# The output projection's bias as a thirteenth product in each row tile, in place of 32 GpSimd additions

## The chip, the cores and the metric

The kernel runs on one core of a Trainium2 chip. The metric is the device time of one execution in microseconds (us); smaller is better. The engines are named as in the profile: PE is TensorE (matrix products), PEld its weight loads, DVE is VectorE, ACT is ScalarE, POOL is GpSimd, SP is SyncE, which issues most transfers.

## What is computed

A gated cross-attention block with a mixture-of-experts layer behind it, on x of 8 x 512 x 512 and a context of 8 x 512 x 384, all float32:

```python
q, k, v = layernorm(x) @ Wq + bq, ctx @ Wk + bk, ctx @ Wv + bv      # 16 heads of 32
a = softmax(clip(q @ k.T * scale)) @ v
x1 = x + tanh(g_xattn) * (a @ Wo + bo)                              # the step that the change touches
probs = softmax(layernorm(x1) @ router_w.T)                         # top 1 of 8 experts, with a capacity
out = x1 + tanh(g_ffn) * p * expert(layernorm(x1))                  # gelu(x @ w1 + b1) @ w2 + b2
```

## The kernel before

Everything up to the router's logits is one block, `attention`; `routing` and `experts` follow, each begun when all engines have finished the one before. `attention` is written as steps. Each engine runs the same loop over a step number `s`, and in each step does what is due: a score tile (PE, L553), its row maximum (DVE, `row_max`, L772), a transposed score tile 22 steps later (PE, L564), its exponential (ACT, L681), a clip of four such tiles on GpSimd (`clip`, L422), the weighing with v and the row sums (PE, L578 and L581). Between them lie the "fills": projections, transposes and the like, each of which fills one PSUM bank on PE and is read by ACT or DVE. A table written out by hand (`PLAN`, `ENDING`, `later`) says in which steps the parts of each fill run. An engine takes its instructions strictly in this order.

`BASE` is the step at which the scores of the eighth and last batch begin. The output projection of all eight batches is done at the end of the block, from `BASE + 47` on, 16 steps for each batch b: fills `("y", t, b)` for the row tiles t = 0 to 3, in steps `BASE + 16*b + 47 + 4*t + k`, k = 0 to 2. Each part k is four products of 128 x 128 by 128 x 512: the low part of the attention output with the high part of Wo, high with low, high with high. For the first two or three batches these steps still carry scores or exponentials of batch 8.

Around each batch, in steps counted from `q = s - BASE - 16*b`:

- SP: `load_att(b)` at 32 reads the attention output back from memory into `raw`; `load_residual(b)` at 39 (earlier or later for the first three) reads x into one of four buffers `res`; `store_x1(b)` at 64. In one step `load_att` comes before `load_residual` before `store_x1`, by batch.
- DVE: `blend(b, g)` (L791, a predicated copy) at 39 to 42; `split_low(b, g)` (L796, raw minus its high part, two inputs from SBUF) at 42 to 45; the reading of y, tile t, into `res` (L739) one step after the fill's last part; `row_stats` (L800) at 51, 55, 59 and 63; `row_sums` at 64, `row_deviation` at 66 (L72 to L78), `row_normalise` (L820) at 67 to 70.
- ACT: `split_high(b, g)` (L664) at 40 to 43.
- POOL: `add_bias(b, t)` (L427) at 46 to 49, which adds the bias row, already multiplied by the gate, to tile t of `res`; `row_deviation(b)` at 65.

With a distance of 16 steps, `split_low(b, 3)` at q = 45 lies before the reading of `y(b-1, 3)` in DVE's order, and PE begins `y(b, 0)` only when `split_low(b, 3)` has ended (`att_low`).

The bias row itself is made once, at `BASE + 44`: PE multiplies the value bias with Wo, DVE adds bo (L731) and multiplies by the gate (L734). The reading of y is then

```python
dve.wait_ge(biased, T * b + n + 1)
dve.wait_ge(fill_full, i + 1)
dve.scalar_tensor_tensor(out=res[b % 4][:, n, :], in0=bank[:], scalar=gate[:, 0:1], in1=res[b % 4][:, n, :],
                         op0=ALU.mult, op1=ALU.add).then_inc(fill_low, 1)
```

Of the kernel before, what the change touches and what calls it, by code (L numbers as in the profile page):

```python
# [80 lines left out]
def attention(nc, keep, early, Wo, x, ctx_in, Wq, bq, Wk, bk, Wv, attn_dram, rows_dram):  # L81
# [83 lines left out]
    with ExitStack() as ctx:  # L165
# [50 lines left out]
        ptmp = sb("ptmp", [P, T])  # L216
        prs = sb("prs", [P, T])
        padrow = sb("padrow", [1, W])
        att_free = sb("att_free", [P, CT, S])
        laid = lambda name, over: nc.alloc_sbuf_tensor_at(name, [P, CT, S], F32, offset=offset[over])  # L220
        res = [laid(f"res{i}", over) for i, over in enumerate(("wk", "cT", "qs0", "ks1"))]
# [56 lines left out]
        att_high = sem("att_high")  # L278
        att_low = sem("att_low")
        res_in = [sem(f"res_in{i}") for i in range(4)]  # L280
        biased = sem("biased")
        stored = [sem(f"stored{i}") for i in range(4)]
        pstats_done = sem("pstats_done")
        paggr_done = sem("paggr_done")
# [129 lines left out]
        @block.gpsimd  # L414
        def _(pool):
            def deviation(b):
                pool.wait_ge(aggr_done, (b + 1) * T)
                pool_rsqrt(pool, keep, rsqrt_done, b * 2, mv[:, :, 1], r0[:])

            def clip(n):  # L420
                pool.wait_ge(exp_done, (n + 1) * HG)
                pool.tensor_scalar(prob[n % QUADS][:], prob[n % QUADS][:], 1.0, EXP_FLOOR, ALU.min, ALU.max).then_inc(clipped, 1)  # L422

            def add_bias(b, t):
                pool.wait_ge(res_in[b % 4], 16 * (b // 4 + 1))
                pool.wait_ge(bias_set, 1)
                pool.tensor_tensor(res[b % 4][:, t, :], res[b % 4][:, t, :], bo_b[:], ALU.add).then_inc(biased, 1)  # L427

            def row_deviation(b):
                pool.wait_ge(paggr_done, (b + 1) * T)  # L430
                pool.wait_ge(pnewton, 4 * b)
                pool_rsqrt(pool, keep, prsqrt_done, 2 * b, pmv[:, :, 1], pr0[:])

            pool.memset(padrow[:], 0.0).then_inc(pad_made, 1)
            pool.memset(rwT[:], 0.0).then_inc(rwT_cleared, 1)
            pool.wait_ge(pad_made, 1)
            pool.wait_ge(rwT_cleared, 1)
            pool.dma_start(rows_dram[N:N + 1, :], padrow[:]).then_inc(pad_out, 16)
            for i in range(SLOTS):
                pool.memset(f32(ks[i][R3:R3 + 1, :, :]), -1.0).then_inc(minus_made, 1)  # L440
            pool.wait_ge(minus_made, SLOTS)
            pool.wait_ge(keep["made"], MADE)
            deviation(0)
            for s in range(LAST):
                if s % BT == 16 and s // BT + 1 < B:
                    deviation(s // BT + 1)
                u = s - TURN
                if 0 <= u < TILES and u % HG == HG - 1:
                    clip(u // HG)
                for b in range(B):  # L450
                    if 0 <= s - BASE - 16 * b - 46 < T:
                        add_bias(b, s - BASE - 16 * b - 46)
                    if s == BASE + 16 * b + 65:
                        row_deviation(b)
            pool.wait_ge(pad_out, 16)

        @block.tensor
        def _(pe):
            def fill(i, part, parts):
# [28 lines left out]
                elif kind == "v":  # L488
                    half, t0 = HALVES[n]
                    cols = slice(half * C // 2, (half + 1) * C // 2)  # L490
                    if n == 0 and part == 0:
                        pe.wait_ge(fill_low, lows(place["c", CKT - 1, b]))
                    if n == 0 and b == 0:
                        pe.wait_ge(w_low, 4)
                    for j in range(part * 2 // parts, (part + 1) * 2 // parts):
                        keys = slice((t0 + j) * P, (t0 + j + 1) * P)
                        for k, (c_, w) in enumerate(((cTl, wvh), (cTh, wvl), (cTh, wvh))):
                            for c in range(CKT):
                                last = pe.matmul(bank[:, j * C // 2:(j + 1) * C // 2], c_[:, c, keys], w[:, c, cols],
                                                 start=(k == 0 and c == 0), stop=(k == 2 and c == CKT - 1))  # L500
                elif kind == "m":
                    pe.wait_ge(top_done, (n + 1) * GT)
                    last = pe.transpose(bank[0:GT, 0:P], top[n % 2][:], ident[:])
                elif kind == "mean":
                    pe.wait_ge(csum_kept, B)
                    for k, w in enumerate((wvl, wvh)):
                        for c in range(CKT):
                            last = pe.matmul(bank[:, part * B:(part + 1) * B], f32(w[:, c, part * P:(part + 1) * P]), csums[:, c, :],
                                             start=(k == 0 and c == 0), stop=(k == 1 and c == CKT - 1))
                elif kind == "bias":  # L510
                    pe.wait_ge(w_in, 80)
                    pe.wait_ge(wo_in, 16)
                    last = pe.matmul(bank[:], bvT[:, part:part + 1].to_broadcast([P, P]), wo[:, part, :],
                                     start=(part == 0), stop=(part == parts - 1))
                elif kind == "rw":
                    pe.wait_ge(w_in, 80)
                    for c in range(CT):
                        last = pe.transpose(bank[:, c * E:(c + 1) * E], rw[:, c * P:(c + 1) * P], ident[0:E, 0:E])
                elif kind == "nan":
                    pe.wait_ge(nan_s, 1)  # L520
                    last = pe.matmul(bank[:, 0:1], ones[:], nan_row[:], start=True, stop=True)
                elif kind == "y":
                    if n == 0 and part == 0:
                        pe.wait_ge(wo_low, CT)
                        pe.wait_ge(att_low, CT * (b + 1))
                    a, w = ((low_part, woh), (high_part, wol), (high_part, woh))[part]
                    for g in range(CT):
                        last = pe.matmul(bank[:], a[b % 2][:, g, n * P:(n + 1) * P], w[:, g, :],
                                         start=(part == 0 and g == 0), stop=(part == 2 and g == CT - 1))
                elif kind == "t":  # L530
                    pe.wait_ge(pxn_done, T * (b + 1))
                    for t in range(T):
                        last = pe.transpose(bank[:, t * P:(t + 1) * P], pxn[b % 2][:, t, n * P:(n + 1) * P], ident[:])
                elif kind == "logits":
                    pe.wait_ge(fill_high, highs(place["t", CT - 1, b]))
                    for c in range(CT):
                        last = pe.matmul(bank[c * STRIP:(c + 1) * STRIP, :], rwT[:, c, :], pxT[:, c, :], start=True, stop=True)
                else:
                    pe.wait_ge(pick_made, 1)
                    pe.wait_ge(fill_high, highs(place["logits", 0, b]))  # L540
                    for t in range(T):
                        last = pe.matmul(bank[:, t * E:(t + 1) * E], lT[:, t * P:(t + 1) * P], pick[:, 0:E], start=True, stop=True)
# [154 lines left out]
        def _(dve):  # L697
# [20 lines left out]
            def low(i):  # L718
# [10 lines left out]
                if kind == "bias":  # L729
                    dve.wait_ge(fill_full, i + 1)  # L730
                    dve.tensor_tensor(bo_b[:], bank[:], bo_b[:], ALU.add).then_inc(fill_low, 1)  # L731
                    dve.wait_ge(fill_low, lows(i))
                    dve.wait_ge(gate_done, 1)
                    dve.tensor_scalar(bo_b[:], bo_b[:], gate[:, 0:1], None, ALU.mult).then_inc(bias_set, 1)  # L734
                    return
                if kind == "y":
                    dve.wait_ge(biased, T * b + n + 1)
                    dve.wait_ge(fill_full, i + 1)
                    dve.scalar_tensor_tensor(out=res[b % 4][:, n, :], in0=bank[:], scalar=gate[:, 0:1], in1=res[b % 4][:, n, :],  # L739
                                             op0=ALU.mult, op1=ALU.add).then_inc(fill_low, 1)  # L740
                    return
# [704 lines left out]
def program(nc, x, ctx_768, g_xattn, g_ffn, Wq, bq, Wk, bk, Wv, bv, Wo, bo, router_w, w1, b1, w2, b2, out):  # L1446
# [8 lines left out]
    with ExitStack() as ctx:  # L1455
        def sb(name, shape, dt=F32):
# [14 lines left out]
        }  # L1471

        early_ctx = ctx.enter_context(ExitStack())
        early = {name: early_ctx.enter_context(nc.sbuf_tensor(name, shape, F32)) for name, shape in (
            ("wo", [P, CT, C]), ("bvT", [P, CT]), ("bo_b", [P, C]), ("gate", [P, 1]), ("rw", [E, C]))}
        early["w_in"] = ctx.enter_context(nc.semaphore("b_w_in"))
        made = keep["made"] = ctx.enter_context(nc.semaphore("made"))
        keep["passed"] = ctx.enter_context(nc.semaphore("passed"))
# [44 lines left out]
```

## Time and profile before

| | us |
|---|---|
| three runs | 2013.71, 2018.46, 2019.57 (median 2018.46) |
| the profiled execution | 2014.18 |
| its span, first to last instruction | 2012.4 |
| PE busy | 1820.5 (90%) |
| DVE busy | 1187.5 (59%) |
| ACT busy | 752.2 (37%) |
| POOL busy | 470.8 (23%) |

The change touches the stretch from about 844 us to 1034 us of the span, one tenth of it. The shares of the whole span therefore say little; the stretch has to be read by itself. In the rows further down a timeline line has the start, the duration, the engine, the line of the kernel, the operation, and behind "[" how long the engine had been idle before and what ended that. Instructions of the same kind that follow each other stand as one row with their count, and since they are pipelined their duration is that from the first start to the last end.

### The profile page before, as it was taken

The numbers are of one execution on the slowest core, as the hardware profiler recorded it, in microseconds if no ns is written. First come the engines' busy times: TensorE is split into PE (matmuls) and PEld (weight loads), VectorE is DVE, ScalarE is ACT, GpSimd is POOL, SyncE is SP. The second block draws the span as 40 slices with busy tenths as digits, with TensorE's granted clock in tenths as the row PEclk, the third lists the DMA queues.
The fourth block names the chain that finished last, engine by engine and source line by source line (L and its number), as shares of the span: only waits on it lengthen the run. The fifth ranks groups of instructions, "written<-read, shape, count | busy, mean of one in ns | idle before, by whom it ended". The sixth has DMA issues, their size and how long they took to land. (4 is left out here: it accounts for less than half of the span.)

```text
span 2012.4 us, 27424 instructions
## 1 busy us (share of the span) xinstructions
PE 1820.5 (90%) x10350; PEld 1367.1 (68%) x10350; DVE 1187.5 (59%) x2092; ACT 752.2 (37%) x1422; POOL 470.8 (23%) x312
## 2 busy tenths in 40 slices
PE   3899999999999999998854999999999999988997
PEld 3555555555555556555644988888888988887996
DVE  3667676766666665788862545553554636565421
ACT  2244444444444443442311433432333324243320
POOL 1133332323332322345311203021121203031001
PEclk9899999999999999999975999999999999989998
DMA  6444444454545433524516633323241424233200
GB/s 204 127 132 137 132 137 132 132 137 127 142 126 138 121 102 91 161 95 148 172 43 143 199 132 105 124 82 102 87 140 65 141 74 132 102 118 102 84 22 31
DMA packets 144254, 237.49 MB, mean 118 GB/s; under 512 B 33095, under 2 KB 37703, under 8 KB 144080
## 3 DMA queue, kind: packets, MB, share of 16 engines
q1 hardware_dynamic: 136400, 214.36, 35.2%
q0 software_dynamic: 7712, 21.09, 3.2%
q8 instruction: 108, 1.77, 0.4%
q14 instruction: 34, 0.28, 0.0%
HBM read 176.35 MB, written 71.63 MB: 123 GB/s over the span
## 5 line engine op out<-in xcount | busy, mean ns | idle before, releaser
L772 DVE TENSOR_REDUCE top<-score_bank 128x1 f32<-128x512 f32 x512 | 348.0, 687 | 271.6 <-PE score_bank L553 271.2
L681 ACT ACTIVATE prob<-turn_bank 128x512 f32<-128x512 f32 x512 | 301.5, 597 | 402.2 <-PE turn_bank L564 401.2
L422 POOL TENSOR_SCALAR prob<-prob 128x2048 f32<-128x2048 f32 x128 | 243.4, 1901 | 570.4 <-ACT prob L681 570.4
L1322 ACT ACTIVATE gel<-up_bank,b1s 128x384 f32<-128x384 f32 x256 | 149.1, 582 | 488.3 <-PE up_bank L1216 466.7
L553 PE MATMUL score_bank<-ks,qs 96*128 96x512 f32 x512 | 232.2, 455 | 37.2 <-DVE top L772 22.2
L1414 DVE CAST hh<-gel 128x768 fp32r<-128x768 f32 x128 | 71.9, 561 | 308.3 <-ACT gel L1322 307.4
L1216 PE MATMUL up_bank<-gTh,w1l 128*128 128x256 f32 (+1 forms) x1024 | 188.9, 308 | 43.3 <-issue 31.5
L553 PEld LDWEIGHTS score_bank<-ks,qs 96*128 96x128 f32 x512 | 98.4, 192 | 173.6 <-issue 103.1
L564 PE MATMUL turn_bank<-qs,ks 97*128 97x512 f32 x512 | 207.0, 404 | 1.3 <-DMA qs<-shift_dram 1.2
L1216 PEld LDWEIGHTS up_bank<-gTh,w1l 128*128 128x128 f32 x1024 | 159.6, 196 | 49.0 <-issue 34.0
L1172 POOL DMA_INDIRECT out<-res,idx_s x48 | 47.5, 991 | 593.2 <-DVE res L1400 588.1
L1216 PE MATMUL up_bank<-gTl,w1h 128*128 128x256 f32 (+1 forms) x1024 | 186.2, 305 | 0.0
L1216 PE MATMUL up_bank<-gTh,w1h 128*128 128x256 f32 (+1 forms) x1024 | 184.9, 303 | 0.0
L1233 PE MATMUL ey_bank<-w2h,hl 128*128 128x512 f32 x576 | 160.0, 399 | 0.0
L1216 PEld LDWEIGHTS up_bank<-gTl,w1h 128*128 128x128 f32 x1024 | 158.5, 196 | 0.0
L1233 PE MATMUL ey_bank<-w2l,hh 128*128 128x512 f32 x576 | 157.6, 395 | 0.0
L1233 PE MATMUL ey_bank<-w2h,hh 128*128 128x512 f32 x576 | 157.6, 395 | 0.0
L1216 PEld LDWEIGHTS up_bank<-gTh,w1h 128*128 128x128 f32 x1024 | 157.1, 194 | 0.0
L1166 POOL DMA_INDIRECT xg<-rows_dram,idx_g x48 | 100.4, 2091 | 225.9 <-DVE res L1393 158.9
L578 PE MATMUL att_bank<-prob,v 128*32 128x512 f32 x1024 | 142.7, 631 | 0.0
L581 PE MATMUL sum_bank<-prob,ones 128*32 128x512 f32 x1024 | 137.8, 611 | 0.0
L1233 PEld LDWEIGHTS ey_bank<-w2h,hh 128*128 128x128 f32 x576 | 108.0, 187 | 26.4
(219 smaller groups left out, 2556.9 us busy)
## 6 DMA issues: line engine op xcount, KB each, us to landing
w1s<-in_L_ffn_w SPq DMA_DIRECT2D x32, 1024.0 KB, 5.0
w2s<-in_L_ffn_w SPq DMA_DIRECT2D x32, 1024.0 KB, 5.2
qs<-parts_q SPq DMA_DIRECT2D x96, 256.0 KB, 4.0
ks<-parts_k SPq DMA_DIRECT2D x96, 256.0 KB, 4.7
xn<-in_x SPq DMA_DIRECT2D x8, 1024.0 KB, 6.3
parts_q<-qh SPq DMA_DIRECT2D x32, 256.0 KB, 2.1
parts_q<-ql SPq DMA_DIRECT2D x32, 256.0 KB, 2.4
parts_k<-kh SPq DMA_DIRECT2D x32, 256.0 KB, 2.6
```

Source lines behind the costliest of these rows:

```text
L422: pool.tensor_scalar(prob[n % QUADS][:], prob[n % QUADS][:], 1.0, EXP_FLOOR, ALU.min, ALU.max).then_inc(clipped, 1)
L553: pe.matmul(score_bank[s % 2][:], qs[g % SLOTS][0:R3, j, t * P:(t + 1) * P], ks[g % SLOTS][0:R3, j, :], start=True, stop=True).then_inc(sc ...
L564: pe.matmul(turn_bank[u % 2][:], ks[g % SLOTS][0:R3 + 1, j, k * P:(k + 1) * P], qs[g % SLOTS][0:R3 + 1, j, :], start=True, stop=True).then ...
L578: pe.matmul(att_bank[j * D:(j + 1) * D, :], v[:, k, h * D:(h + 1) * D], prob[n % QUADS][:, j, :], start=(k == 0), stop=(k == T - 1))
L581: last = pe.matmul(sum_bank[j * D:(j + 1) * D, :], ones[:, 0:D], prob[n % QUADS][:, j, :], start=(k == 0), stop=(k == T - 1))
L681: act.activation(prob[n % QUADS][:, j, :], turn_bank[u % 2][:], ACT.Exp).then_inc(exp_done, 1)
L772: dve.tensor_reduce(top[g % 2][:, n:n + 1], score_bank[s % 2][:], AX_X, ALU.max).then_inc(top_done, 1)
L1166: pool.indirect_dma_start(xg[:, k, :], None, rows_dram, bass.IndirectOffsetOnAxis(ap=idx_g[:, k:k + 1], axis=0), bounds_check=N, oob_is_er ...
L1216: last = pe.matmul(up_bank[n % 2][:, 0:width], w[:, k, f * P:(f + 1) * P], t[:, k, half * HALF:half * HALF + width], start=(i == 0 and k = ...
L1233: last = pe.matmul(y_bank[k][:], h[:, f, k * P:(k + 1) * P], w[:, f, :], start=(c == 0 and i == 0 and f == 0), stop=(c == CH - 1 and i == ...
L1322: act.activation(gel[f % 2][:, half * HALF:(half + 1) * HALF], up_bank[n % 2][:, 0:HALF], ACT.Gelu, bias=b1s[:, c * FT + f:c * FT + f + 1] ...
L1414: dve.tensor_copy(hh[s][:, f, :], gel[f % 2][:]).then_inc(hh_done, 1)
```

## The change

The bias row is no longer multiplied by the gate. DVE makes a tile `bias_rows` from it, in the place of `wo` (whose last reader is `wo_low`): the row rounded to fp32r in partitions 0 to 63, and what the rounding left in partitions 64 to 127. A second tile, `share`, is 128 x 128 and holds 2/128 everywhere. The product of the two adds high plus low, that is the bias, to every row of the bank. It is appended as a thirteenth product to each of the 32 y tiles. GpSimd's 32 additions go, with the semaphore `biased`; DVE waits for the residual's transfer itself, once a batch.

```diff
+        share = sb("share", [P, P], F32R)
+        bias_rows = nc.alloc_sbuf_tensor_at("bias_rows", [P, C], F32R, offset=early["wo_offset"])
...
-            def add_bias(b, t):
-                pool.wait_ge(res_in[b % 4], 16 * (b // 4 + 1))
-                pool.wait_ge(bias_set, 1)
-                pool.tensor_tensor(res[b % 4][:, t, :], res[b % 4][:, t, :], bo_b[:], ALU.add).then_inc(biased, 1)
...
             pool.memset(padrow[:], 0.0).then_inc(pad_made, 1)
+            pool.memset(f32(share[:]), 2.0 / P).then_inc(share_made, 1)
             pool.memset(rwT[:], 0.0).then_inc(rwT_cleared, 1)
...
                 for b in range(B):
-                    if 0 <= s - BASE - 16 * b - 46 < T:
-                        add_bias(b, s - BASE - 16 * b - 46)
                     if s == BASE + 16 * b + 65:
                         row_deviation(b)
...
                     for g in range(CT):
                         last = pe.matmul(bank[:], a[b % 2][:, g, n * P:(n + 1) * P], w[:, g, :],
-                                         start=(part == 0 and g == 0), stop=(part == 2 and g == CT - 1))
+                                         start=(part == 0 and g == 0), stop=False)
+                    if part == 2:
+                        if n == 0 and b == 0:
+                            pe.wait_ge(share_made, 1)
+                            pe.wait_ge(bias_set, 2)
+                        last = pe.matmul(bank[:], share[:], bias_rows[:], start=False, stop=True)
...
                     dve.wait_ge(fill_low, lows(i))
-                    dve.wait_ge(gate_done, 1)
-                    dve.tensor_scalar(bo_b[:], bo_b[:], gate[:, 0:1], None, ALU.mult).then_inc(bias_set, 1)
+                    dve.wait_ge(wo_low, CT)
+                    dve.tensor_copy(bias_rows[:], bo_b[:]).then_inc(bias_set, 1)
+                    dve.wait_ge(bias_set, 1)
+                    low_rows = slice(P // 2, P)
+                    dve.tensor_tensor(bias_rows[low_rows, :], bo_b[low_rows, :], f32(bias_rows[low_rows, :]),
+                                      ALU.subtract).then_inc(bias_set, 1)
                     return
                 if kind == "y":
-                    dve.wait_ge(biased, T * b + n + 1)
+                    if n == 0:
+                        dve.wait_ge(res_in[b % 4], 16 * (b // 4 + 1))
+                    if n == 0 and b == 0:
+                        dve.wait_ge(gate_done, 1)
                     dve.wait_ge(fill_full, i + 1)
```

## Rows read from the trace of the kernel before

**Rows 1.** Waits of PE from 840 to 1040 us: total, times, longest

```profile
PE score_bank L553 <- DVE top L772: 6.7, 2, 3.8
PE proj_bank L528 <- DVE ks L796: 4.9, 2, 2.7
PE score_bank L528 <- DVE xTl L796: 4.5, 2, 2.7
PE proj_bank L528 <- DVE xTl L796: 3.2, 1, 3.2
PE proj_bank L528 <- DVE res L739: 1.8, 1, 1.8
```

**Rows 2.** Timeline around the first y tile of the fifth batch, three engines

```profile
945.74 5.44 POOL L427 TENSOR_TENSOR res<-res,bo_b 128x512 f32<-128x512 f32 x3 [7.38 <-DMA res<-in_x]
947.18 4.55 DVE L796 TENSOR_TENSOR xTl<-xn,xTh 128x512 fp32r<-128x512 f32 x3
948.06 1.06 PE L537 MATMUL score_bank<-pxT,rwT 128*32 128x512 f32 x8
951.65 0.74 DVE L739 SCALAR_TENSOR_TENSOR res<-proj_bank,gate,res 128x512 f32<-128x512 f32 x1
951.88 1.16 PE L528 MATMUL score_bank<-wqh,xTl 128*128 128x512 f32 x4 [2.75 <-DVE xTl L796]
```

**Rows 3.** Timeline of DVE: three splits while POOL is idle

```profile
932.05 1.88 DVE L796 TENSOR_TENSOR ks<-att_free,qs 128x512 fp32r<-128x512 f32 x3
```

**Rows 4.** L796 alone, third to eighth batch: stretch; length, DVE busy (count), PE clock, DMA share

```profile
903.56:908.60 5.04, 5.03 (x3) 1.00 0.15 54
927.30:934.00 6.70, 3.63 (x4) 1.00 0.10 39
945.90:951.80 5.90, 5.24 (x4) 1.00 0.00 0
965.20:970.00 4.80, 4.13 (x4) 1.00 0.00 0
984.40:989.10 4.70, 4.13 (x4) 1.00 0.01 2
1001.30:1007.10 5.80, 5.21 (x4) 1.00 0.00 0
```

**Rows 5.** Timeline: a clip and a split together in the second batch, and the third

```profile
872.98 1.90 POOL L422 TENSOR_SCALAR prob<-prob 128x2048 f32<-128x2048 f32 x1 [4.37 <-ACT prob L681]
873.27 2.14 DVE L796 TENSOR_TENSOR ks<-att_free,qs 128x512 fp32r<-128x512 f32 x1
902.82 1.90 POOL L422 TENSOR_SCALAR prob<-prob 128x2048 f32<-128x2048 f32 x1 [3.32 <-ACT prob L681]
908.74 1.20 PE L528 MATMUL proj_bank<-wqh,xTl 128*128 128x512 f32 x4 [3.19 <-DVE xTl L796]
```

**Rows 6.** Timeline of PE: two parts of a y tile, one behind the other

```profile
1011.89 1.09 PE L528 MATMUL score_bank<-wql,qs 128*128 128x512 f32 x4
1012.82 1.10 PE L528 MATMUL score_bank<-wqh,qs 128*128 128x512 f32 x4
```

**Rows 7.** All engines by stretch: length, busy of PE, PEld, DVE, ACT, POOL; PE clock; DMA share

```profile
909.76:913.64 3.88, 3.88 (x11) 3.05 (x10) 0.60 (x5) 1.19 (x2) 0.42 (x1) 0.56 0.89 273
970.61:975.05 4.44, 4.44 (x12) 3.48 (x13) 1.05 (x5) 0.00 (x0) 2.48 (x3) 0.62 0.86 255
989.24:993.68 4.44, 4.44 (x23) 3.72 (x24) 2.85 (x9) 0.93 (x2) 2.48 (x3) 1.00 0.69 213
```

**Rows 8.** Timeline: the gate's product on the bias row, and the first y tile's last part

```profile
844.27 0.49 DVE L734 TENSOR_SCALAR bo_b<-bo_b,gate 128x512 f32<-128x512 f32 x1
851.82 1.18 PE L528 MATMUL proj_bank<-wqh,xTh 128*128 128x512 f32 x4
```

**Rows 9.** Timeline: SP's two loads, and what follows on them on DVE and POOL

```profile
990.24 0.45 SPq L355 DMA_DIRECT2D att_free<-attn_dram  x1
998.01 1.97 DVE L791 COPY_PREDICATED att_free<-nan_mask,meanv 128x512 f32<-128x512 int32 x3
1001.74 4.78 POOL L427 TENSOR_TENSOR res<-res,bo_b 128x512 f32<-128x512 f32 x3 [8.21 <-DMA res<-in_x]
```

**Rows 10.** Line L796 in 840 to 1040 us: min/median/max ns of one; and one blend (timeline)

```profile
L796 DVE TENSOR_TENSOR xTl<-xn,xTh x15: 677/1204/2403, 840.6 to 988.4; 128x512 fp32r<-128x512 f32 x15
963.96 1.37 DVE L791 COPY_PREDICATED att_free<-nan_mask,meanv 128x512 f32<-128x512 int32 x1
```

More of the change, by code:

```diff
@@ L280, in attention @@
         res_in = [sem(f"res_in{i}") for i in range(4)]
-        biased = sem("biased")
+        share_made = sem("share_made")
         stored = [sem(f"stored{i}") for i in range(4)]
@@ L1473, in program @@
         early_ctx = ctx.enter_context(ExitStack())
+        wo_offset = nc.sbuf_base
         early = {name: early_ctx.enter_context(nc.sbuf_tensor(name, shape, F32)) for name, shape in (
             ("wo", [P, CT, C]), ("bvT", [P, CT]), ("bo_b", [P, C]), ("gate", [P, 1]), ("rw", [E, C]))}
+        early["wo_offset"] = wo_offset
         early["w_in"] = ctx.enter_context(nc.semaphore("b_w_in"))
```

## The prediction

> **What bounds the kernel now.** The change acts only in the last fifth of the attention block, so I read the waits of PE there first. They are few, and they have one shape [rows 1]. Six of them stand in front of the first y tile of a batch, the third to the eighth, and all wait for DVE: five for a split (L796), one for the reading of the batch before (L739), which stands behind the splits in DVE's order. They are 3.2, 2.2, 2.75, 1.8, 1.75 and 2.7 us long (the rows give totals and longest ones; the fifth batch's 2.75 is in [rows 2]), together 14.4 us. Between them PE runs without a gap worth naming. The other wait, 6.7 us in two pieces, stands in front of score tiles, before any batch's y but the first.
>
> Then the timeline around one such wait, to see why DVE is late [rows 2]. POOL begins its three additions to the residual at 945.74 and ends them at 951.18. DVE has three splits in the same time, and they take 4.55 us. PE ends the logits' products at 949.12 and stands until the last split is over. Three splits while POOL is idle take 1.88 us [rows 3]. The reader is to see that PE waits for DVE, and that DVE is slow where POOL adds. The splits of the six batches by themselves [rows 4] take 5.03, 3.63, 5.24, 4.13, 4.13 and 5.21 us; clean, three take 1.88 and four 1.88 + 0.68 = 2.56 us (0.68 is the shortest in [rows 10]). The transfers' share is 0.00 in three of these stretches, so it isn't they that stretch the splits.
>
> **Part 1, the additions go.** The excess of the splits is 3.15, 1.07, 2.68, 1.57, 1.57 and 2.65 us. Blends that lie beside an addition lose as well: one takes 1.37 us [rows 10] where three take 1.97 [rows 9], that is 0.66 each. I add 0.4 for the fourth batch, 0.6 for the sixth and 0.2 for the seventh. In the third batch part of the excess isn't the additions': a clip is on POOL from 902.82 to 904.72 [rows 5]. A split that met a clip in the second batch ended 0.53 us behind it (872.98 + 1.90 against 873.27 + 2.14). By that the third batch's first split ends at 905.25 with or without the additions, about 1.05 us late, and they answer for 2.1. PE gets back the smaller of wait and excess: 2.1, 1.5, 2.7, 1.8, 1.75 and 2.65, together 12.5 us. About 1.1 and 0.7 us of wait stay in the third and fourth batch.
>
> The Trainium skill says in "GPSIMD Engine Reference", Key points, that GpSimd shares its SBUF interfaces with VectorE, and that contention arises with DVE instructions in a two-port mode or with two SBUF inputs. This trace agrees for the splits, which have two SBUF inputs; the reading of y, with one input from PSUM, takes 0.74 us in [rows 2] beside a clean neighbourhood. By that rule all of the clip's collisions stay, since the clips stay.
>
> What comes next when the wait is gone? PE's own stream: its period for a batch becomes its work. DVE's order then has some 14 to 15 us of work in a period of 16 to 17, so PE bounds, and DVE's readings follow it.
>
> **Part 2, the thirteenth product.** 32 products of 128 x 128 by 128 x 512 are added, and nothing hides them once PE bounds. Two parts of four products begin 0.93 us apart [rows 6], so one costs 0.2325 us and 32 cost 7.4 us. The weight load of `share` lies beside the product before, as those of all others do. From below: what lies ahead of a wait that DVE still sets costs nothing, about three products, 0.7 us. From above: products at the low clock (0.56 and 0.62 of full in [rows 7]) take nearly twice as long; eight such would add 1.9 us. I take 7.4.
>
> The Trainium skill gives 131 ns as the sustained spacing of matmuls with 512 columns ("TensorE: Matmul & The Clock Gate", Back-to-back issue gap); by it the 32 would cost 4.2 us and the result would be 3.2 us lower. No row here shows such a spacing.
>
> **Part 3, the clock.** After the waits of the third and sixth batch PE's granted clock falls from the 2.4 GHz level towards the 1.2 GHz level: mean 0.56 in 3.88 us and 0.62 in 4.44 us; after that of the seventh it stays at 1.00 in a stretch of equal length [rows 7]. At mean 0.56 and 0.62 the stretches hold 1.7 us each more than at 1.00 (3.88 x 0.44, 4.44 x 0.38); I count 1.5, as not all of it is streaming. A fall that a wait brought goes with the wait. The sixth batch's wait goes wholly, the third's by two thirds: I take 1.5 and half of 1.5, together 2.2 us; the ends are 0 and 3.
>
> **Part 4, the bias row.** DVE loses a multiplication of 0.49 us [rows 8] and gets a copy and a subtraction on half the partitions. Neither form is in the trace; the nearest are that multiplication and a split, 0.49 to 0.68 each, so DVE does 0.5 to 0.9 us more, once, near 844. In the same place three additions go that stretch one split by half a microsecond. Its first reader is the first y tile's last part, at 851.82, seven microseconds later [rows 8]. I take 0, with 0.9 as the upper end if row maxima behind it come late. `share` is one memset ahead of POOL's first work, while POOL waits for DVE anyway: 0.
>
> **Part 5, the residual's wait moves to DVE.** Behind it on DVE stand all readings and the next batch's splits. In the eighth batch the load lands when POOL begins, 1001.74 [rows 9], and DVE reads the first y tile more than 8 us later. It is hidden; without that cover it would cost what the load is late. POOL's `row_deviation` no longer stands behind three additions: 0, it waits for DVE.
>
> **The sum.** -12.5 + 7.4 - 2.2 = -7.3 us. Against the profiled execution, 2014.18, that is 2006.9. The profiled one lies 4.3 us under the median of 2018.46; the four executions (three runs and the profiled) have a mean of 2016.5. I apply the sum to that mean: 2009.2 us.
>
> **Rivals.**
> - *The splits are stretched by something that stays* (DVE's own order, ACT's high parts that each split waits for). Then the waits stand, and PE pays 7.4 us in full: 2016.5 + 7.4 = 2023.9, slower. It decides where less than 7.4 of the 12.5 us come back, six tenths. Against it: the clean three of [rows 3] stand in the same order with the same ACT work. For it: only one such clean group of three is in the rows. 7%.
> - *The transfer of the attention output takes the wait's place.* It is issued at 990.24, and the blends begin 7.8 us later [rows 9], just when it may have landed. The loop is: load, blends and splits, reading of y, store, next load. With the excess gone it is 7.8 + 7.1 (blend to reading, 9.7 less 2.65) + 0.5 = 15.4 us, against PE's 18.0 - 2.7 + 0.9 = 16.2. PE bounds by 0.8 us. If loads take a microsecond or two longer in the shorter period, some 6 us are lost again over six batches: 2015, within 0.3%. 13%.
> - *The clock falls as often, or in other places.* Without Part 3 the sum is -5.1, at 2011.4; with two or three more falls of 1.5 us it is near -1, at 2015. 15%, nearly all within 0.3%.
> - *The change doesn't do what it says*, a product that takes two or four times as long as its neighbours because of its tile's kind: +7.4 or more on top, 2016 to 2030. All 512-column products in the y rows have one duration, so 2%.
> - *More comes back*: both falls, and the third and fourth batch's remaining waits by another alignment with the clips: -12.5 - 1.8 - 3 + 7.4 = -9.9, at 2006.6. 10%.
>
> The forecast has the other 53%.
>
> **How the numbers follow.** A measurement of this kernel can tell about 0.3%, 6 us. The forecast of -7.3 is close to that bound: with 0.4 of its 0.53 I put it beyond, as well as the 10% of more and a part of the clock's case, together 0.55. Within 0.3% are 0.13 of the forecast, the loads, and most of the clock's case: 0.36. Slower is 0.09. The range takes in the forecast's own, 2004 to 2014 with its ends for clock and products and the scatter of the runs, and reaches up to the loads' and the clock's cases, not to the slower ones: 2003 to 2018.
>
> **What would show each step.** POOL has no L427, and L796 in the six stretches falls to about 1.9 and 2.6 us except beside clips (Part 1). PE's waits for L796 and L739 fall from 14.4 to about 2 us. Each y tile's last part has five products at a spacing of 0.23 us (Part 2). The granted clock near the sixth batch's first tile stays at 1.00 (Part 3). DVE shows no wait for the residual's load (Part 5). The prediction is wrong if the splits stay at 4 us and more, or if a new wait stands at the blends.

## The result: 17.8 us faster, more than the range had

| | before | after |
|---|---|---|
| median (us) | 2016.82 (4 runs, 2013.71 to 2019.57) | 1998.98 (4 runs, 1997.61 to 2000.70) |
| ratio | | 0.9912 (0.9894 to 0.9931) |
| profiled execution, its span (us) | 2014.18, 2012.4 | 2000.70, 1998.7 |

Forecast were 2009.2 us and a range from 2003 to 2018. The sign was right and the size too small by more than half. PE's waits after, from 838 to 1018 us (total, times, longest), are these; those of 3.2, 4.9, 4.5 and 1.8 us in [rows 1] have become one of 0.7.

```profile
PE score_bank L554 <- DVE top L780: 5.6, 3, 2.6
PE proj_bank L538 <- ACT pxT L616: 0.9, 1, 0.9
PE score_bank L538 <- ACT pxT L616: 0.9, 1, 0.9
PE proj_bank L543 <- ACT sumT L621: 0.8, 1, 0.8
PE proj_bank L524 <- DVE xTl L804: 0.7, 1, 0.7
PE score_bank L534 <- DVE pxn L828: 0.6, 1, 0.6
```

The splits (L796, now L804) alone, in stretches that answer to those of [rows 4]: length, DVE busy (count), PE's granted clock, DMA share. Four take 2.56 us, three 1.88, as the clean ones of [rows 3]. The first row is that of the third batch, where a clip is still beside them.

```profile
900.18:903.80 3.62, 3.57 (x3) 1.00 0.19 72
924.40:926.40 2.00, 1.88 (x3) 1.00 0.35 131
938.90:942.00 3.10, 2.56 (x4) 1.00 0.00 0
955.70:958.90 3.20, 2.55 (x4) 1.00 0.02 5
```

To see where the time went I cut the stage at DVE's reading of each batch's first y tile. Before, then after; columns: stretch, length, busy of PE, PEld, DVE, ACT and POOL with counts, PE's clock, DMA share, GB/s.

```profile
854.63:887.22 32.59, 29.71 (x150) 16.81 (x142) 26.15 (x42) 11.65 (x20) 14.27 (x8) 0.90 0.31 105
887.22:913.91 26.69, 23.50 (x120) 14.17 (x112) 22.18 (x35) 10.93 (x19) 13.81 (x11) 0.94 0.30 94
937.22:955.01 17.79, 15.04 (x82) 11.60 (x82) 16.11 (x31) 5.27 (x10) 7.90 (x7) 1.00 0.53 178
955.01:975.33 20.32, 18.51 (x99) 14.62 (x97) 15.78 (x31) 6.66 (x13) 8.33 (x7) 0.92 0.56 183
975.33:992.38 17.05, 15.25 (x82) 11.67 (x81) 15.04 (x31) 5.38 (x10) 6.83 (x6) 1.00 0.42 155
```

```profile
852.30:883.94 31.64, 28.99 (x150) 17.01 (x146) 25.33 (x41) 11.65 (x20) 8.06 (x4) 0.95 0.32 106
883.94:907.74 23.80, 23.13 (x124) 13.76 (x116) 18.44 (x36) 11.04 (x19) 7.93 (x7) 1.00 0.28 96
929.87:945.80 15.93, 15.93 (x86) 12.34 (x86) 13.31 (x30) 5.27 (x10) 1.21 (x2) 1.00 0.62 204
945.80:963.52 17.72, 17.72 (x103) 14.11 (x101) 13.30 (x31) 6.54 (x13) 1.21 (x2) 1.00 0.57 189
963.52:979.46 15.94, 15.94 (x87) 12.39 (x85) 13.33 (x31) 5.32 (x10) 1.21 (x2) 1.00 0.51 182
```

From the fourth batch on PE is busy for the whole period after; before, it was not, and DVE had 1.7 to 2.8 us more to do. Up to the eighth batch the clock has no fall left except in the first stretch. In the last period, from the eighth batch's reading to the start of the routing, it still falls (0.97 after, 1.00 before; 0.93 and 0.89 in second traces).

A period from the first batch's reading to the second's is called "1 to 2", and so on; "8 to routing" is the last. All experiments are read by these periods, since most of them repeat to some hundredths of a microsecond from trace to trace where the clock doesn't differ. The whole time doesn't: in the traces of this study the first y tile is read anywhere from 850.7 to 861.3 us, and what follows on the routing's start takes 972.7 to 978.5 us with the same work.

| us | 1 to 2 | 2 to 3 | 3 to 4 | 4 to 5 | 5 to 6 | 6 to 7 | 7 to 8 | 8 to routing |
|---|---|---|---|---|---|---|---|---|
| before | 32.59 | 26.69 | 23.31 | 17.79 | 20.32 | 17.05 | 17.98 | 23.81 |
| before, second trace | 32.33 | 26.66 | 23.31 | 17.79 | 20.11 | 17.05 | 19.14 | 25.99 |
| after | 31.64 | 23.80 | 22.13 | 15.93 | 17.72 | 15.94 | 15.94 | 24.84 |
| after, second trace | 30.19 | 23.78 | 22.13 | 15.94 | 17.71 | 15.94 | 15.95 | 25.61 |
| no product | 31.24 | 23.00 | 21.43 | 15.02 | 16.79 | 15.25 | 15.25 | 24.90 |
| no product, second trace | 32.58 | 23.01 | 21.43 | 15.01 | 16.79 | 15.25 | 15.25 | 26.23 |
| two products | 29.84 | 24.45 | 22.97 | 16.87 | 18.61 | 16.87 | 16.85 | 28.35 |
| product and unread additions | 29.80 | 25.62 | 23.04 | 17.56 | 18.49 | 17.05 | 17.91 | 27.67 |
| the same, second trace | 29.79 | 25.59 | 23.88 | 17.59 | 18.19 | 17.04 | 17.91 | 27.69 |
| product and unread scalings | 30.07 | 24.49 | 22.23 | 16.46 | 17.69 | 16.35 | 16.62 | 26.61 |
| additions held back, no product | 32.40 | 23.34 | 23.22 | 16.98 | 17.57 | 16.37 | 16.98 | 25.58 |
| splits of the first three batches one step later | 29.98 | 24.73 | 22.14 | 15.93 | 17.71 | 15.93 | 15.96 | 27.64 |
| half and half | 29.90 | 23.34 | 21.68 | 15.69 | 17.25 | 15.50 | 15.50 | 25.28 |

### The profile page after: what moved, and what is told of

It is laid out like the page before. It is cut to its first block and busy times, and to the rows that moved or that the text cites. A ratio compares the mean times of both kernels' runs of the same rounds, so it can differ in the third digit from the quotient of the medians.

```text
span 1998.7 us, 27403 instructions
## 1 busy us (share of the span) xinstructions
PE 1820.1 (91%) x10382; PEld 1368.8 (68%) x10382; DVE 1168.8 (58%) x2093; ACT 751.5 (38%) x1422; POOL 419.2 (21%) x281
## 5 line engine op out<-in xcount | busy, mean ns | idle before, releaser
L1241 PEld LDWEIGHTS ey_bank<-w2l,hh 128*128 128x128 f32 x576 | 108.0, 187 | 26.4
```

Of the source, the lines that this page charges most:

```text
L1241: last = pe.matmul(y_bank[k][:], h[:, f, k * P:(k + 1) * P], w[:, f, :], start=(c == 0 and i == 0 and f == 0), stop=(c == CH - 1 and i == ...
```

## The experiments

**The additions or the wait for them: `idle_adds`.** The changed kernel gets the additions back, to a scratch tile, and no other engine waits for them.

```diff
+            def idle_add(b, t):
+                pool.wait_ge(res_in[b % 4], 16 * (b // 4 + 1))
+                pool.wait_ge(bias_set, 1)
+                pool.wait_ge(scratched, T * b + t)
+                pool.tensor_tensor(scratch[:], bo_b[:], bo_b[:], ALU.add).then_inc(scratched, 1)
```

> The changed kernel with its products, and beside them 32 GpSimd additions of the same shape at the old place and behind the old waits, whose result goes to a scratch tile nobody reads. No engine waits for them. Theory A (the additions cost time by stretching DVE's splits): PE's waits of 2 to 3 us in front of the first y tiles come back, 12 to 18 us slower than the changed kernel, 2011 to 2017, since the waits absorb part of the products. Rival C (it was the wait of DVE for the additions, or the longer POOL queue, that cost): within 3 us of the changed kernel, about 1999.

Measured: 2010.97 us, ratio 0.9990 (0.9971 to 1.0010), that is the kernel before. In the fifth batch's timeline the pattern of [rows 2] is back:

```profile
943.76 1.28 POOL L432 TENSOR_TENSOR scratch<-bo_b 128x512 f32<-128x512 f32 x1 [0.17 <-POOL scratch L432]
944.07 2.97 DVE L814 TENSOR_TENSOR xTl<-xn,xTh 128x512 fp32r<-128x512 f32 x2
945.21 1.28 POOL L432 TENSOR_TENSOR scratch<-bo_b 128x512 f32<-128x512 f32 x1 [0.17 <-POOL scratch L432]
947.18 1.17 PE L534 MATMUL score_bank<-wqh,xTl 128*128 128x512 f32 x4 [1.60 <-DVE xTl L814]
```

Two splits take 2.97 us where clean ones take 1.3, though they share no data with the additions. The part of rival C that is a wait for the result falls: the splits are stretched with nobody waiting. POOL's queue is as long again here, so its length is not excluded by this run; `late_adds` below has the same 32 additions in POOL's queue and unstretched splits. The periods 4 to 5, 6 to 7 and 7 to 8 are those of before within 0.23 us, although this kernel has four products more in each: they fill time in which PE waited. The waits in front of the first y tiles are together 8.5 us (2.6, 2.5, 2.5 and 0.9), against 14.4 before.

A second trace:

> The changed kernel with 32 unread additions beside its products, for a second trace. Theory A: batches four to eight take 17.6, 18.5, 17.1 and 17.9 us again. Theory G: the clock between the first and second batch's reading is 1.00 again, as the product is there; theory E: as likely below.

Measured: 2012.30 us, a single run. Its periods repeat the first trace's within 0.03 us except 3 to 4, 0.8 longer, and 5 to 6, 0.3 shorter. The clock is at 1.00 between the first and second batch again.

**The product's price: `no_product` and `two_products`.**

```diff
                                          start=(part == 0 and g == 0), stop=False)
...
-                        last = pe.matmul(bank[:], share[:], bias_rows[:], start=False, stop=True)
```

> The changed kernel without the thirteenth product in each y tile; the bias row is still made but not used, so x1 lacks the bias. Theory A (PE bounds the stage and each product costs its spacing): 32 x 0.2325 = 7.4 us faster than the changed kernel, at about 1991.6, PE's waits in the stage stay under 2 us. Theory B (DVE or the loads are the next bound right behind PE): under 3 us faster, 1996 to 1999, and PE gets new waits for L804 or for the loaded tiles.

Its whole time is 2020.56 us. It can't be compared: without the bias the router chooses otherwise, and the part from routing to the end takes 998.9 us in place of 978.5. The stage can. From the fourth to the eighth batch's reading it takes 62.31 us against 65.53 with the product: 3.22 us for 16 products, 0.20 each. PE's waits for splits are 1.3 us, under the 2 us of theory A. Here too PE is busy for a whole period (columns as above):

```profile
964.44:979.69 15.25, 15.25 (x82) 11.67 (x81) 13.32 (x31) 5.31 (x10) 1.21 (x2) 1.00 0.54 183
```

```diff
+                        last = pe.matmul(bank[:], share[:], bias_rows[:], start=False, stop=False)
                         last = pe.matmul(bank[:], share[:], bias_rows[:], start=False, stop=True)
```

> The changed kernel with the thirteenth product issued twice, with half the share each. Theory A: another 7.4 us, at about 2006.4, and no new wait. If the products were partly hidden (DVE or the loads close to binding): 3 to 6 us.

Measured: 2001.19 us, ratio 0.9951 (0.9937 to 0.9965), 0.39 and 0.35 points above the changed kernel's 0.9912 and 0.9916, 7 to 8 us. The stretch of 16 takes 69.20 us, 3.67 more, 0.229 each: the spacing of [rows 6]. So the second product costs its full spacing, and of the first 16 about two are hidden (16 x 0.2325 is 3.72, 3.22 was paid). They are hidden in the periods 6 to 7 and 7 to 8, where four products cost 0.69 us and not 0.92. Without the product PE stands there for 0.23 us behind eight transposes and begins the next y product 0.14 us after a split has ended (976.40, 976.54); after, it begins 0.14 us after one as well (975.95, 976.09), with no stand. One product each time fills a wait that DVE sets, which the prediction had as its lower bound.

**Only the overlap: `late_adds`.** The kernel before, with the additions held until the splits are done.

```diff
+                pool.wait_ge(att_low, CT * (b + 1))
                 pool.tensor_tensor(res[b % 4][:, t, :], res[b % 4][:, t, :], bo_b[:], ALU.add).then_inc(biased, 1)
...
-                    if 0 <= s - BASE - 16 * b - 46 < T:
+                    if s in (BASE + 16 * b + 46, BASE + 16 * b + 47):
                         add_bias(b, s - BASE - 16 * b - 46)
                     if s == BASE + 16 * b + 65:
                         row_deviation(b)
+                    if s in (BASE + 16 * b + 50, BASE + 16 * b + 51):
+                        add_bias(b, s - BASE - 16 * b - 48)
```

> The kernel before, with the 32 additions kept and no product, but each batch's additions held on GpSimd until that batch's four splits are done (a wait on att_low), the last two behind row_deviation. Theory A (only the overlap of additions and splits costs): PE's long waits go as in the changed kernel and no product is paid, so 5 to 7 us faster than the changed kernel, 1992 to 1994. Rival D (the additions' mere work or their wait costs, wherever they lie): the time of the kernel before, 2015 to 2019.

Measured: 2004.29 us, ratio 0.9955 (0.9940 to 0.9971): half-way between the theories. PE's waits in front of the first y tiles are 7.4 us (3.8, 3.0 and 0.6), half of the 14.4 before, although the splits are clean, all 24 of the last six batches between 666 and 687 ns. The last two additions meet the small operations of `row_deviation`, which take 0.16 us each when alone; in the kernel before only the fourth met one of them:

```profile
967.31 2.55 POOL L428 TENSOR_TENSOR res<-res,bo_b 128x512 f32<-128x512 f32 x2
967.93 0.69 DVE L72 TENSOR_TENSOR ptmp<-pr 128x4 f32<-128x4 f32 x1
968.66 1.22 DVE L74 SCALAR_TENSOR_TENSOR ptmp<-pmv,ptmp 128x4 f32<-128x4 f32 x1
```

An operation of four columns is held for a microsecond. The first ends 0.01 us behind the first addition (968.62), the second 0.02 us behind the second (969.88). What an addition costs DVE here therefore isn't a share of its neighbour's length but the time until the addition is over.

**Both: `half_half`.** Tiles 0 and 1 get the bias by additions held back, tiles 2 and 3 by the product. The two additions that met the small operations are the ones that go.

```diff
-                                         start=(part == 0 and g == 0), stop=False)
-                    if part == 2:
+                                         start=(part == 0 and g == 0), stop=(n < 2 and part == 2 and g == CT - 1))
+                    if part == 2 and n >= 2:
...
+                    if s in (BASE + 16 * b + 46, BASE + 16 * b + 47):
+                        add_bias(b, s - BASE - 16 * b - 46)
...
+                    dve.tensor_scalar(bo_b[:], bo_b[:], gate[:, 0:1], None, ALU.mult).then_inc(bias_set, 1)
...
+                    if n < 2:
+                        dve.wait_ge(biased, 2 * b + n + 1)
```

> A mixture: the bias of row tiles 0 and 1 by GpSimd's additions, held until the batch's splits are done; that of tiles 2 and 3 by the product. In late_adds a batch of the steady part took 16.4 to 17.6 us, since its last two additions stretch DVE's small operations behind them; without additions and products it took 15.25 and 16.8, with four products 15.9 and 17.7. Theory A: two additions lie wholly beside the reading of y and the statistics, and half the products are saved: 15.5 and 17.2 us a batch, 3 us less in the stage than the changed kernel, 1994 to 1997. If two additions still stretch something before the next split: 15.9 and more, no gain.

Measured: 1989.47 us, ratio 0.9879 (0.9860 to 0.9899), the fastest of all. The periods from 4 to 8 are 15.50 to 15.69 and 17.25, as theory A had them; together they take 63.94 us, against 65.53 after and 62.31 with no bias at all. From the first to the eighth batch it takes 138.86 us, against 143.10 and 141.64 after and 137.98 and 139.32 with no bias, where the clock in 1 to 2 is another in some of them. The two additions lie where DVE reads PSUM and gathers statistics, neither of which is stretched, and end before `row_deviation`:

```profile
938.16 2.55 POOL L431 TENSOR_TENSOR res<-res,bo_b 128x512 f32<-128x512 f32 x2 [11.59 <-DVE xTl L816]
938.69 0.69 DVE L820 BATCH_NORM_STATS2 pstats<-res 128x6 f32<-128x512 f32 x1
939.42 0.38 DVE L827 BATCH_NORM_AGGREGATE pmv<-pstats 128x2 f32<-128x6 f32 x4
940.67 0.20 POOL L64 TENSOR_TENSOR pr<-pmv,eps 128x4 f32<-128x4 f32 x1
942.00 0.16 DVE L72 TENSOR_TENSOR ptmp<-pr 128x4 f32<-128x4 f32 x1
```

The intervals of 0.9879 (up to 0.9899) and of the changed kernel's 0.9916 (0.9894 to 0.9939) overlap a little, so the gain in the whole time is likely rather than certain; in the periods it is plain.

**One input in place of two: `idle_scales`.**

```diff
-                pool.tensor_tensor(scratch[:], bo_b[:], bo_b[:], ALU.add).then_inc(scratched, 1)
+                pool.tensor_scalar(scratch[:], bo_b[:], 1.0, None, ALU.mult).then_inc(scratched, 1)
```

> The changed kernel with 32 GpSimd operations on the same 128 x 512 tile, at the place of the old additions and unread by anyone, but with one input in place of two (a scaling). Theory A with the time that POOL is busy as the price: such an operation should take less than half of the addition's 1.28 us, the three in front of the splits stretch them by under 1.5 us, PE's waits stay under 1 us, and the time is within 2 us of the changed kernel. If it is the mere collision that costs and not its length, the splits are stretched as by the additions and the time is that of idle_adds, 10 us and more above.

Measured: 2000.17 us, ratio 0.9929 (0.9902 to 0.9956). The first half of the expectation was wrong: a scaling is shown with 1.5 us, longer than an addition. The rest held nearly: the time is 2.7 us above the changed kernel's 1997.47 below where 2 were allowed, and PE's longest wait for a split is 1.1 us where 1 was. The splits behind a scaling:

```profile
991.56 1.49 POOL L432 TENSOR_SCALAR scratch<-bo_b 128x512 f32<-128x512 f32 x1 [0.18 <-POOL scratch L432]
992.79 1.69 DVE L814 TENSOR_TENSOR ks<-att_free,qs 128x512 fp32r<-128x512 f32 x2
993.23 1.58 POOL L432 TENSOR_SCALAR scratch<-bo_b 128x512 f32<-128x512 f32 x1 [0.18 <-POOL scratch L432]
```

Two splits lose 0.4 us, a fourth of what the additions took from them, and the four periods from the fourth batch on are together 1.6 us longer than after, against 5.5 with additions. Two things could make the difference: that there is one input, or that the scaling is in DVE's way for only a part of the 1.5 us shown (spans on POOL are rough). The trace speaks for the second. An operation that begins with a scaling is held for 0.42 us, and one with two inputs from SBUF that begins 1.07 us into the same scaling takes its usual time:

```profile
885.55 1.50 POOL L432 TENSOR_SCALAR scratch<-bo_b 128x512 f32<-128x512 f32 x1
885.61 0.58 DVE L72 TENSOR_TENSOR ptmp<-pr 128x4 f32<-128x4 f32 x1 [0.70 <-POOL pr L66]
886.62 0.17 DVE L78 TENSOR_TENSOR prs<-pr,ptmp 128x4 f32<-128x4 f32 x1
```

Why the first 0.42 us count and the rest do not is open. A clip, which has one input too but four times the columns, does hold a split for its whole length [rows 5].

**Chance or not: `after_again` and `before_again`.**

> The changed kernel once more, beside the kernel before on one chip, with a second trace. In the first pair of traces the stage from the first to the eighth batch's first y reading got 12.6 us shorter; about 2.5 us more came from the score tiles ahead of it, where a clip and a split fell together in one trace and not in the other. Theory E (that part is chance from run to run): batches four to eight have the same periods again within 0.3 us (15.9 to 17.7), while the low clock near 843 us may be back, and the ratio lies between 0.991 and 0.994. Rival F (that part belongs to the change): no low clock near 843 us again, ratio 0.991.

> The kernel before once more, for a second trace. Theory E: batch periods as in the first trace where no low clock lies in them (17.8, 18.6 without the fall, 17.1, 18.0); whether the clock falls in the third and sixth batch differs from run to run. Rival F: the clock falls in the same places as in the first trace.

Measured: 1997.47 us, ratio 0.9916 (0.9894 to 0.9939); the single run of before 2013.60. The periods from 2 to 3 up to 6 to 7 repeat within 0.02 us after and within 0.21 before, and before the clock has fallen in the same places again (0.94 and 0.92), and in two more, 7 to 8 (0.93) and 8 to routing (0.89). For the first two that is what rival F said, and not chance. The low clock near 843 us is back in the second trace of the changed kernel. In its first trace a split had won against a clip; in its second, as in both of before, the clip won. After, first trace, then second:

```profile
840.81 2.45 POOL L424 TENSOR_SCALAR prob<-prob 128x2048 f32<-128x2048 f32 x1 [4.04 <-ACT prob L682]
840.83 0.68 DVE L804 TENSOR_TENSOR xTl<-xn,xTh 128x512 fp32r<-128x512 f32 x1
842.16 0.50 PE L554 MATMUL score_bank<-ks,qs 96*128 96x512 f32 x1 [2.07 <-DVE top L780]
```

```profile
837.27 1.89 POOL L424 TENSOR_SCALAR prob<-prob 128x2048 f32<-128x2048 f32 x1 [4.04 <-ACT prob L682]
837.29 2.41 DVE L804 TENSOR_TENSOR xTl<-xn,xTh 128x512 fp32r<-128x512 f32 x1
840.36 0.75 PE L554 MATMUL score_bank<-ks,qs 96*128 96x512 f32 x1 [3.81 <-DVE top L780]
```

The starts are shown 0.02 us apart both times, so what decides between the two can't be read here: once the clip grows from 1.89 to 2.45, once the split from 0.68 to 2.41, and only the latter makes PE wait 1.7 us longer. Theory E holds for this part.

**The clips' share: `later_splits`.**

```diff
-                    if 42 <= q < 42 + CT:
-                        split_low(b, q - 42)
+                    first = 43 if b < 3 else 42
+                    if first <= q < first + CT:
+                        split_low(b, q - first)
```

> The changed kernel with the four splits of the first three batches one step later in DVE's order (43 to 46 in place of 42 to 45). In the trace after, PE waits 2.1, 0.9, 2.65 and 0.7 us near 842, 845, 874 and 904 us, each behind a split that fell together with a clip, and the clock falls once behind it. If the row maximum then comes ahead of the collision: 3 to 5 us faster than the changed kernel, near 0.990 of before. If the collision only moves to the next row maximum: the same as the changed kernel within 2 us.

Measured: 1999.52 us, ratio 0.9925 (0.9901 to 0.9950): 2 us above the changed kernel's 1997.47, within the noise. PE's waits for row maxima fell from 5.6 to 3.5 us, and those for splits rose from 0.7 to 4.3. The collision only moved.

**The clock between the first and second batch: `no_product_again`.**

> The changed kernel without the thirteenth product again (x1 lacks the bias), for a second trace. In three of four traces of kernels without the product PE's clock was low for about 5 us near 876 us (mean 0.89 to 0.90 from the first to the second batch's reading, 0.95 in the fourth), in five of six with it it wasn't (1.00, and 0.95). Theory G (the fall depends on what PE issues there): below 1.00 again. Theory E (chance): as likely 1.00.

Its clock there is 0.90:

```profile
853.53:886.11 32.58, 29.71 (x150) 16.85 (x142) 25.18 (x41) 11.64 (x20) 8.04 (x4) 0.90 0.30 106
```

Over all traces: without the product (before and `no_product` twice each, `late_adds`) the clock is below 1.00 in this stretch in five of five; with it in one of eight. So the clock goes with the product here, though most of these kernels differ in other things as well. It holds for this stretch alone: in the period 8 to routing the clock is below 1.00 in all eight with the product (0.80 to 0.97) and in four of five without it (0.85 to 1.00). The two periods together take 55.2 to 58.2 us with the product and 56.1 to 58.8 without. The unread additions change nothing in that, `idle_adds` has 1.00 twice:

```profile
854.53:884.33 29.80, 26.85 (x142) 16.31 (x145) 25.54 (x41) 11.64 (x20) 11.98 (x7) 1.00 0.27 90
```

## Why the forecast was too small, step by step

The mean of two traces each, against the prediction's terms, period by period:

| us | 1 to 2 | 2 to 3 | 3 to 4 | 4 to 5 | 5 to 6 | 6 to 7 | 7 to 8 | 8 to routing | sum |
|---|---|---|---|---|---|---|---|---|---|
| forecast | +0.9 | -1.9 | -0.6 | -1.8 | -2.4 | -0.8 | -1.7 | +0.9 | -7.3 |
| measured | -1.5 | -2.9 | -1.2 | -1.9 | -2.5 | -1.1 | -2.6 | +0.3 | -13.4 |

- *What bounds the stage* was read rightly: DVE, slowed where POOL adds, held PE up. `idle_adds` shows it, and the three periods from 4 to 7 came out within 0.3 us of the forecast. In the first traces the six periods from the second to the eighth batch lost 16.4 us when additions and product were both left out (123.1 before, 106.7 without the product); 12.5 + 2.2 = 14.7 was forecast for that.
- *Part 1, the waits*: 12.5 us forecast, 13.7 came back (14.4 to 0.7). The step that failed was the remainder in the third and fourth batch, 1.1 and 0.7 us; it is 0.7 and 0. The third batch's splits gave back less than forecast (5.03 to 3.57 us, 1.5 against 2.1), but the blend beside a clip ahead of them took 1.93 us before and 1.34 after, and with the products in its way PE comes to the tile 0.5 us later, so that part of the wait is filled and not gained. Ahead of the fourth, DVE's small operation L72 took 1.25 us before and 0.16 after, and a row normalisation beside a clip 2.09 and 1.04 (914.36 us). I priced splits and blends beside additions only. What the shifted clips gave is the alignment of which the rival *more comes back* spoke, and not to be counted on. Two rows of before, then one of after:

```profile
916.53 1.25 DVE L72 TENSOR_TENSOR ptmp<-pr 128x4 f32<-128x4 f32 x1 [1.87 <-POOL pr L66]
919.48 2.09 DVE L820 TENSOR_SCALAR pxn<-res,pmv,prs 128x512 f32<-128x512 f32 x1
910.49 0.16 DVE L72 TENSOR_TENSOR ptmp<-pr 128x4 f32<-128x4 f32 x1 [2.00 <-POOL pr L66]
```

- *Part 2, the products*: mechanism right, size a little too large. 28 of them cost 143.10 - 137.98 = 5.1 us in the pair of traces with an equal clock (0.95 in 1 to 2), not 6.5; part of them fills waits, as above. A product of this shape does not come closer than 0.228 us to the next in these traces. The 131 ns of the Trainium skill's page "TensorE: Matmul & The Clock Gate", Back-to-back issue gap, do not show for it. The prediction's "no row here shows such a spacing" goes too far: the products of 128 x 32 by 128 x 512 in [rows 2] (L537, eight in 1.06 us) begin about 0.1 us apart.
- *Part 3, the clock*: the step that failed most. I let a fall go with the wait that preceded it, and only that, 2.2 us. By the same working (length times what the clock lacks of 1.00, an upper bound) the seven periods up to the eighth batch held 6.5 and 8.1 us of low clock before, and 1.6 and 0 after: an estimate of 6.5 us gone. The largest part, 2.6 us, lay between the first and second batch, where no wait was to go and I had counted nothing. This period took 31.2 to 32.6 us in the traces without the product, 29.8 to 30.2 in seven of eight with it. The forecast missed this period by 2.4 us. The products were entered as a pure cost; in this period they seem to pay themselves back. In 2 to 3 they don't: there the clock is 1.00 without additions and product too, and the product costs 0.8 us (23.01 to 23.80). `idle_adds` has a wait of 2.5 us there and 1.00, where before has 3.2 us and 0.94; whether the shorter wait or the products keep the clock up isn't separated. Which property of PE's work the clock answers to was not tried. The gap in 7 to 8 comes for the most part from the second trace of before, with a clock of 0.93 there; between the first traces, both at 1.00, the change is -2.0 us.
- *Part 4, the bias row*: right at nothing. The cast takes 0.80 us (0.43 where no clip is beside it) and the subtraction 0.69, and their first reader begins 6 us behind them.
- *Part 5, the residual*: right; no wait of DVE for a load has appeared, and nothing of the rival about transfers.
- *The rest.* The medians differ by 17.8 and, in the second comparison, 16.6 us; the stage by 13.4. The other 3 to 4 us lie ahead of the stage and behind it, where the code is the same, and where single traces of one kernel differ by as much (the race of clip and split is 1.7 of them). Whether they belong to the change isn't settled.

The rival *more comes back* was the right case, at 10%, and even it ended too high (2006.6 against 1998.98), as it too held the clock to be a matter of waits alone. It also had no term for what the additions did to operations other than splits and blends.

## What to carry to other kernels

An elementwise addition on GpSimd is no free work: look which operations of VectorE are due beside it, and count for each that works from SBUF to SBUF and begins behind it, even one of four columns, the time until the addition ends. Before such work is moved to another engine at a price, look for a place beside readings of PSUM or statistics; two of four additions had one here, and a mixture beat both pure forms. And where the engine that gets the new work is TensorE with a falling clock in the rows, the work may not be only a cost: let its range reach below nothing.

## What the runs showed of the hardware

- A VectorE operation from SBUF to SBUF that begins behind a GpSimd addition or clip is held until that ends, whatever its own size: 0.16 us became 1.22 (L74), 0.68 became 2.41 (a split beside a clip). Beside a scaling of 1.5 us it was held for 0.42 only. The Trainium skill ("GPSIMD Engine Reference", Key points) names shared SBUF interfaces, and contention with VectorE's instructions in a two-port mode or with two SBUF inputs; these traces agree for two inputs and add the size.
- One input doesn't protect an operation of VectorE: beside a clip the row normalisation took 1.02 us in place of 0.54 (after, 889 us), and a scaling of 16 x 128 took 1.84 in place of 0.22 (L759).
- It works both ways, and a VectorE operation that is first goes through: after, a split that begins at 900.18 takes 0.67 us, and the clip that begins 0.07 us behind it 2.36 in place of 1.90.

```profile
900.25 2.36 POOL L424 TENSOR_SCALAR prob<-prob 128x2048 f32<-128x2048 f32 x1 [4.14 <-ACT prob L682]
```

- The readings of PSUM (0.75 us) and the statistics (0.69) were never stretched.
- With the added products PE's granted clock stayed at 1.00 in one stretch in seven traces of eight, and without them it fell there in five of five; the stretch took 29.8 to 30.2 us against 31.2 to 32.6. In the last period of the stage the clock fell with the products in all eight.
